# Three scratch tiles in idle PSUM banks, and some of SyncE's transfers issued by ScalarE

### Which function is being tuned?

```python
# tower: attention by hashes; each chunk of 64 sorted tokens sees itself and the chunk before it
buckets = argmax(concatenate([rot, -rot], -1), -1); order = argsort(buckets)
out = softmax(q k / sqrt(dh)) v        # per hash, mean over 4 hashes
...
# experts
s, idx = top_k(sub_scores, 8)                                   # two halves of 128 keys
all_scores = (s[:, :, 0, :, None] + s[:, :, 1, None, :]).reshape(-1, H, K * K)
all_idx = (idx[:, :, 0, :, None] * E + idx[:, :, 1, None, :]).reshape(-1, H, K * K)
best_s, best_pos = top_k(all_scores, 8)
indices = take_along_axis(all_idx, best_pos, axis=-1)
x = gelu(einsum('nd,nhkd->nhk', q_tok, w_down_embed[indices]))
out = einsum('nhk,nhkd->nd', x * softmax(best_s), w_up_embed[indices])
```

### What was edited?

`seen`, `pair_i` and `rot_max` leave SBUF and become views of the PSUM tensors `ps_pair[0]`, `ps_pair[1]` and `ps_wide[0]` and `[1]` (`rot_max` one for each tile). VectorE waits for the last exponential of the sequence before it writes `seen`, as the scores use the same bank. ScalarE issues both stores of the outputs and both copies of the side numbers to DRAM, and looks whether the side rows of both columns have landed; SyncE did its share of these before. The first round of ScalarE's loop is written out ahead of the loop.

```diff
-    side_safe = nc.dram_tensor("side_safe", (1, P), I32, kind="Internal").ap()
-    act_safe = nc.dram_tensor("act_safe", (1, P), I32, kind="Internal").ap()
+    side_safe = nc.dram_tensor("side_safe", (len(SIDES), P), I32, kind="Internal").ap()
...
-        rot_max = sb("rot_max", [P, ORDERS])
-        seen = sb("seen", [P, TILES, ORDERS, CHUNKS])
-        pair_i = sb("pair_i", [P, TILES * HEADS, CAND])
+        seen = ps_pair[0][:, 0:TILES * ORDERS * CHUNKS].rearrange("p (t o c) -> p t o c", t=TILES, o=ORDERS)
+        pair_i = ps_pair[1][:, 0:TILES * HEADS * CAND].rearrange("p (n c) -> p n c", c=CAND)
+        rot_max = [ps_wide[t][:, 0:ORDERS] for t in range(TILES)]
...
 SyncE
-            def store(it, t):
-                sp.wait_ge(out_ready.sem, out_ready.at(it, t + 1))
-                sp.dma_start(out[bass.ds(it * SEQ + t * P, P), :], out_rows[:, t, :]).then_inc(stored[t].sem, 16)
-            def save_numbers(it):
-                sp.wait_ge(index_ready[1].sem, index_ready[1].at(it, 1))
-                sp.dma_start(side_safe.rearrange("a p -> p a"), side_index[:, 1:2]).then_inc(side_saved.sem, 16)
             def fetch_numbers(it):
-                sp.wait_ge(side_saved.sem, side_saved.at(it, 16))
-                sp.dma_start(side_line, side_safe).then_inc(side_fetched.sem, 16)
+                sp.wait_ge(side_saved.sem, side_saved.at(it, side_saved.per))
+                sp.dma_start(side_line, side_safe[1:2, :]).then_inc(side_fetched.sem, 16)
-            def expert_here(it):
-                for here in side_part:
-                    sp.wait_ge(here.sem, here.at(it, here.per))
-                sp.sem_inc(side_here.sem, 1)
...
 ScalarE
             def save_numbers(it):
                 act.wait_ge(index_ready[1].sem, index_ready[1].at(it, 1))
-                act.dma_start(act_safe.rearrange("a p -> p a"), side_index[:, 0:1]).then_inc(act_saved.sem, 16)
+                for n in range(len(SIDES)):
+                    act.dma_start(side_safe[n:n + 1, :].rearrange("a p -> p a"), side_index[:, n:n + 1]).then_inc(side_saved.sem, 16)
             def fetch_numbers(it):
-                act.wait_ge(act_saved.sem, act_saved.at(it, 16))
-                act.dma_start(act_line, act_safe).then_inc(act_fetched.sem, 16)
+                act.wait_ge(side_saved.sem, side_saved.at(it, side_saved.per))
+                act.dma_start(act_line, side_safe[0:1, :]).then_inc(act_fetched.sem, 16)
+            def store(it, t):
+                act.wait_ge(out_ready.sem, out_ready.at(it, t + 1))
+                act.dma_start(out[bass.ds(it * SEQ + t * P, P), :], out_rows[:, t, :]).then_inc(stored[t].sem, 16)
             def expert_here(it):
-                for here in act_part:
+                for here in act_part + side_part:
                     act.wait_ge(here.sem, here.at(it, here.per))
                 act.sem_inc(act_here.sem, 1)
-            def head(it, tower=True):
+            def head(it, tower=True, previous=True):
                 scale_rows(0, it)
+                if previous:
+                    store(it - 1, 1)
                 bend(1, it)
...
                 if tower:
                     softmax(it + 1)
+                store(it, 0)
                 expert_rows(range(11, 15))
...
 VectorE
-                    step(dve.tensor_reduce(rot_max[:, :], rot_abs[:, t, :, :], AX_X, ALU.max))
+                    step(dve.tensor_reduce(rot_max[t], rot_abs[:, t, :, :], AX_X, ALU.max))
...
+                dve.wait_ge(weights_ready.sem, weights_ready.at(it, HEADS))
                 dve.tensor_tensor(seen[:, :, :, 1:CHUNKS], own[:, :, :, 1:CHUNKS], own[:, :, :, 0:CHUNKS - 1], ALU.add)
...
                     if (g, s) == SIDE_ACT:
                         dve.wait_ge(act_here.sem, act_here.at(it, 1))
-                    if (g, s) == SIDE_SP:
-                        dve.wait_ge(side_here.sem, side_here.at(it, 1))
```

More of the change, by code:

```diff
@@ L287, in build @@
         ids_fetched = sig("ids_fetched", 16)
-        side_saved = sig("side_saved", 16)
+        side_saved = sig("side_saved", 16 * len(SIDES))
         side_fetched = sig("side_fetched", 16)
         side_part = [sig(f"side_part{n}", 16 * IDS_AT_ONCE // 2) for n in range(2 * P // IDS_AT_ONCE)]
-        side_here = sig("side_here", 1)
-        act_saved = sig("act_saved", 16)
         act_fetched = sig("act_fetched", 16)
@@ L426, in expert_rows, with embeddings @@
                         sp.dma_start(side_bytes[first + n:first + n + 1, :], table_flat[:, bass.ds(number, ROW_BYTES)]).then_inc(here.sem, 16)
-            def expert_here(it):
-                for here in side_part:
-                    sp.wait_ge(here.sem, here.at(it, here.per))
-                sp.sem_inc(side_here.sem, 1)
             parts = range(P // IDS_AT_ONCE)
-            def embeddings(it, stores):
+            def embeddings(it):
                 sp.wait_ge(ids_fetched.sem, ids_fetched.at(it - GATHERED_FIRST, 16))
@@ L439, in embeddings @@
                 embed_rows(it, 0, parts)
-                if stores:
-                    store(it - 3, 1)
-                save_numbers(it - 2)
                 embed_rows(it, 1, parts[:2])
@@ L456, in side_column @@
                 expert_rows(it, parts[1:])
-                expert_here(it)
-                store(it, 0)
             sp.wait_ge(ids_clamped, 1)
@@ L465, in _ @@
             fetch_ids(2)
-            embeddings(2, False)
+            embeddings(2)
             with nc.Fori(1, batches - 2, engines=(mybir.EngineType.SP,), hint_back_edge=True) as i:
@@ L471, in _ @@
                 sp.sem_inc(sync_passed, 1)
-                embeddings(i + 2, True)
+                embeddings(i + 2)
             side_column(batches - 3)
-            store(batches - 3, 1)
             for it in (batches - 2, batches - 1):
-                save_numbers(it)
                 fetch_numbers(it)
                 side_column(it, wait_embeddings=False)
-                store(it, 1)
             for t in range(TILES):
@@ L1000, in _ @@
             tail(-1, groups=False)
-            with nc.Fori(0, batches - 2, engines=(mybir.EngineType.Activation,), hint_back_edge=True) as i:
+            head(0, previous=False)
+            tail(0)
+            with nc.Fori(1, batches - 2, engines=(mybir.EngineType.Activation,), hint_back_edge=True) as i:
                 head(i)
@@ L1007, in _ @@
             tail(batches - 1, tower=False, next_one=False)
+            store(batches - 1, 1)
         @block.vector
@@ L1154, in buckets @@
                     dve.wait_ge(abs_taken.sem, abs_taken.at(it, t + 1))
-                    step(dve.tensor_reduce(rot_max[:, :], rot_abs[:, t, :, :], AX_X, ALU.max))
+                    step(dve.tensor_reduce(rot_max[t], rot_abs[:, t, :, :], AX_X, ALU.max))
                     for o in quarters(ORDERS):
                         dve.tensor_tensor(rot_hit[:, o, :], rot_abs[:, t, o, :],
-                                          rot_max[:, o].unsqueeze(2).to_broadcast([P, ORDERS // 4, ROTS]), ALU.is_equal)
+                                          rot_max[t][:, o].unsqueeze(2).to_broadcast([P, ORDERS // 4, ROTS]), ALU.is_equal)
                     dve.drain()
```

### Where does the old version spend its time?

How to read it: one execution, slowest core, us unless ns; L and a number is a source line. 1 busy time by engine, 2 the same in 40 slices (tenths; PEclk the granted TensorE clock), 3 DMA queues, 4 the chain that set the end, 5 groups by cost and what they waited for, 6 DMA issues and landing times.

```text
span 10426.5 us, 189562 instructions
## 1 busy us (share of the span) xinstructions
PE 6605.0 (63%) x20174; PEld 3889.9 (37%) x20174; DVE 8234.4 (79%) x43175; ACT 3855.1 (37%) x10954; POOL 7769.9 (75%) x8077
## 2 busy tenths in 40 slices
PE   5666666666666666666666666666666666666664
PEld 3333333333334333333333333333333433333332
DVE  6878788787788888877887888878878788788784
ACT  1333333333343333333333334333334333333332
POOL 2777777777777777777777777777777777777777
PEclk6777777777777777777777777777777777777776
DMA  1444444444444444444444444434344444444443
GB/s 43 108 107 108 107 107 108 108 108 108 107 108 107 107 108 107 108 107 108 106 109 108 108 108 107 108 107 108 107 107 107 108 107 108 108 107 106 109 107 101
DMA packets 493239, 1102.60 MB, mean 106 GB/s; under 512 B 183023, under 2 KB 233646, under 8 KB 492270
## 3 DMA queue, kind: packets, MB, share of 16 engines
q0 software_dynamic: 387776, 1059.84, 41.2%
q1 hardware_dynamic: 78766, 26.26, 1.1%
q10 hardware_dynamic: 25728, 8.49, 0.4%
HBM read 1085.41 MB, written 8.52 MB: 105 GB/s over the span
## 4 chain that ended last, share of the span: by engine, by line
POOL 53%; issue 20%; DVE 11%; PE 10%; ACTq 3%; DMA 1%; DVEq 1%; ACT 1%; POOLq 0%; SPq 0%; PEldq 0%
POOL ring L512 53%; DVE half_i L1270 2%; ACTq L914 2%; PE ps_mix L723 2%; DVE half_s L1265 2%; DMA ring<-table,x_index 1%; DVE ring L1352 1%; PE ps_wide L643 1%; PE ps_wide L602 1%; PE ps_wide L569 1%; PE ps_wide L684 1%; PE ps_wide L576 1%; PE ps_pair L712 1%; ACTq L909 1%; DVEq L1013 1%
## 5 line engine op out<-in xcount | busy, mean ns | idle before, releaser
L512 POOL DMA_INDIRECT ring<-table,x_index x8064 | 7761.6, 962 | 2571.4 <-issue 2447.4
L723 PE MATMUL ps_mix<-ring,cst 128*128 128x512 f32 (+1 forms) x4096 | 2411.6, 746 | 1185.5 <-ACT ring L887 979.5
L887 ACT ACTIVATE ring<-ring,value 128x128 f32<-128x128 f32 x8064 | 2413.8, 387 | 855.7 <-DVE value L1359 647.5
L1352 DVE SCALAR_TENSOR_TENSOR ring<-ring,x_expert 128x128 f32<-128x128 f32 x8064 | 1796.6, 285 | 458.1 <-DMA ring<-table,x_index 453.3
L723 PEld LDWEIGHTS ps_mix<-ring,cst 128*128 128x128 f32 x4096 | 982.9, 249 | 2440.3 <-issue 1130.1
L563 PE MATMUL ps_tr<-cst,xhat 128*128 128x128 f32 x512 | 156.5, 403 | 1375.5 <-DVE xhat L1096 1375.3
L643 PE MATMUL ps_wide<-masked_v,weights 128*128 128x272 f32 x4096 | 951.6, 393 | 9.2 <-DVE ring L1074 9.2
L643 PEld LDWEIGHTS ps_wide<-masked_v,weights 128*128 128x128 f32 x4096 | 779.7, 190 | 199.8 <-issue 31.3
L882 ACT ACTIVATE gelu<-dot 128x16 f32<-128x16 f32 x512 | 108.4, 212 | 1609.2 <-DVE ring L1352 1529.7
L1352 DVE DVE_READ_ACCUMULATOR ring<-ring,x_expert 128x1 f32 x8064 | 638.9, 79 | 0.0
L563 PEld LDWEIGHTS ps_tr<-cst,xhat 128*128 128x128 f32 x512 | 70.6, 186 | 1505.0 <-DVE xhat L1096 1490.4
(11 more groups left out here) (216 smaller groups left out, 10288.3 us busy)
## 6 DMA issues: line engine op xcount, KB each, us to landing
emb_rows<-emb SPq DMA_DIRECT2D x15872, 0.5 KB
side_rows<-table ACTq DMA_DIRECT2D x8192, 1.0 KB
side_rows<-table SPq DMA_DIRECT2D x8192, 1.0 KB
ring<-table,x_index POOLq DMA_INDIRECT x8064
out<-out_rows SPq DMA_DIRECT2D x128, 64.0 KB
w_sb<-w POOLq DMA_DIRECT2D x2, 512.0 KB, 6.4
act_safe<-side_index ACTq DMA_DIRECT2D x64, 0.5 KB
ids_col<-act_safe ACTq DMA_DIRECT2D x64, 0.5 KB
```

Source lines behind the costliest of these rows:

```text
L512: pool.indirect_dma_start(out=ring[:, g % RING, s, :, :].rearrange("p a d -> p (a d)"), out_offset=None, in_=table, in_offset=bass.Indirec ...
L723: mm = pe.matmul(ps_mix[:, 0:k, :], ident, ring[:, g % RING, n:n + k, 1, :], start=(first and n == 0), stop=(g % (GROUPS // TILES) == GROU ...
L887: ins = act.activation(slot(g, s)[:, 1, :], slot(g, s)[:, 1, :], ACT.Copy, scale=value[:, g % RING, s:s + 1])
L1352: ins = dve.scalar_tensor_tensor(row, row, 1.0, x_expert[:, t, :], ALU.mult, ALU.mult, accum_out=dot[:, g % 2, s:s + 1])
```

### What were the times without the change?

| | |
|---|---|
| time, median of 3 runs | 10422.62 us (10421.24 to 10423.53) |
| the profiled execution, its own time | 10428.31 us |
| its span | 10426.5 us |
| VectorE (DVE) busy | 8234.4 us, 79% |
| GpSimd (POOL) busy | 7769.9 us, 75% |
| TensorE (PE) busy | 6605.0 us, 63% |
| ScalarE (ACT) busy | 3855.1 us, 37% |

### Did it help?

The kernel now needs 0.66% less time.

The changed kernel takes 10,353.08 us (median of 4 runs, 10,351.69 to 10,356.21) against 10,423.08 us before (4 runs): 70.0 us less, a ratio of 0.9934 with a 95% interval of 0.992 to 0.9948.

The account below looks back on a forecast made before the run. The prediction took GpSimd's gathers and the pauses ahead of them to bound the kernel. A gain of 75 us from shorter gathers, less about 10 us for ring slots, with zero for the moved transfers, gave 10,357 us, range 10,332 to 10,400 us.

Parts of the forecast that it names:

- GpSimd bounds the kernel and only a shorter gather moves the end: GpSimd: gathers 7,761.6 us plus pauses 2,447.4 us fill 10,209 of 10,426.5 us; only shorter gathers or GpSimd waits move the end.
- VectorE's durations stay and its new wait is met already: VectorE: its own durations should stay, and its new wait for the last exponential should be met already.
- the tiles bring 75 us: Gathers under VectorE's products: 0.65 us a sequence for `seen`, 0.52 us for `pair_i`, nothing counted for `rot_max`; 75 us in all.
- the work moved from SyncE to ScalarE counts zero: ScalarE: four more issues per sequence on an engine 37% busy, off GpSimd's path, counted as zero.
- 10 us go to ring slots not yet free: GpSimd: once quicker, it meets some ring slots not yet free; about 10 us taken off the gain.
- ScalarE, waiting for SyncE's rows, might stop the kernel: Strongest way to slower: ScalarE stopped 2 us per sequence, 128 us outweighing the 75, 10,475 us; chance of slower 0.05.

### Why was the prediction right, and where it was not?

The forecast was 10,357 us, within 10,332 to 10,400 us; measured were 10,353.08 us, 70.0 us less than before. The gain comes from GpSimd's gathers, which lost 69.6 us once VectorE's products read one operand from PSUM; it reaches the end only because the same change shortens SyncE's loop, which was as long as GpSimd's. The forecast had the first half and left out the second. Three of its terms were off and nearly cancelled, so that it came within 4 us is in part luck.

**That GpSimd bounds the kernel and only a shorter gather moves the end: right for the main cause, but GpSimd was not the only bound.** The gathers went from 7,761.6 to 7,692.0 us. The cause is the place of one operand: with only `seen` moved to PSUM, the gathers lost 44.6 us, and the product itself took the same time (431 ns after 433 ns). With only the transfers moved, the gathers stayed at 7,758.5 us and the time at 10,417.5 us beside 10,417.55 us before. The Trainium skill, on its page "SBUF — State Buffer", section "Who interferes with whom", says that a VectorE instruction with two inputs in SBUF contends with a GpSimd instruction that reads SBUF, and that one with at most one such input, outside the two-port modes, does not. The trace agrees, with 1.11 us for a gather under the old product with `seen` and 0.94 to 0.96 us under the new. The same section infers that such a product leaves the making of descriptors alone. The gather here also reads its row numbers from SBUF, and no run here shows which part of it is lengthened.

**That VectorE's durations stay and its new wait is met already: right.** The products with `seen` took 428 ns after 433 ns, and VectorE's idle time before it writes `seen` went from 4.8 to 10.8 us over all 64 sequences.

**That the tiles bring 75 us: 5 us too much, with two terms mis-sized.** It counted 0.65 us per sequence for `seen`, 42 us in all, 0.52 us for `pair_i`, 33 us, and nothing for `rot_max`. A gather beside which VectorE ran no product took 0.946 us on average, in both kernels. Beyond that, the gathers that overlap products with `seen` took 40.5 us too long before the change and 0.7 us after it; those beside products with `pair_i` 23.4 and 6.7 us; those beside products with `rot_max` 6.5 and 0.0 us. So `seen` was sized well, and `pair_i` at about twice what it gave: one gather read off at 1.20 us stood for all, while the 261 gathers that overlap these products took 1.04 us on average. `rot_max` was not nothing: in all four kernels that keep it in SBUF these gathers took 6.5 to 9.7 us too long, in all four that have it in PSUM no more than alone, within 0.2 us. The forecast had said that it might give some us. The rest of the 69.6 us, some 7 us, fell on gathers that overlap none of these products.

**That the work moved from SyncE to ScalarE counts zero: the step that failed.** By itself it does count zero (it is three issues and the look whether SyncE's rows have landed, not four issues). But it is what lets the gain through: with the three tiles in PSUM and SyncE's transfers left where they were, the kernel took 10,398.91 us, only 18.6 us less than the kernel before beside it (10,417.55 us), though its gathers were as short as in the changed kernel (7,692.7 us). SyncE's own loop of 384 row transfers, two stores, a copy and a look ran 159.67 us in the sequence read off, against 158.4 us that GpSimd then needed; VectorE waited 211.1 us for SyncE's look (8.5 us before), and GpSimd's waits for row numbers rose from 117.0 to 175.3 us. In the changed kernel SyncE has time left: it waits 4.6 us a sequence for VectorE. The forecast looked for the load on ScalarE, which took the work without harm, and did not ask how full SyncE was: the profile counts issuing as no work, so that a full SyncE has no busy share.

**That 10 us go to ring slots not yet free: wrong.** GpSimd's waits for slots were 7.0 us before and 2.7 us after. So the gain was put 5 us too high and then lowered by 10 us for nothing; by luck the sum fits better than its terms.

**That ScalarE, waiting for SyncE's rows, might stop the kernel: it did not.** With the look alone put back on SyncE the time was 10,355.85 us, the same within the noise.

### What carries over to other kernels?

Where GpSimd's gathers are the bound, look in the timeline at what VectorE does while a gather runs long, and take the mean of many such gathers, not one; an operand moved to an idle PSUM bank can be worth more than a shorter instruction. Before counting such a gain in full, measure the loop of every engine, those that only issue transfers too: from one issue to the same issue a round later, with its waits taken off; an engine that hardly waits in its loop may be a bound too, whatever its busy share. When two bounds lie close together, a part of a change that is worth nothing alone may be what the other part needs.

### What did the runs show of the hardware?

Issuing can fill an engine: with only the tiles moved to PSUM, a row transfer cost SyncE 23.20 / 64 = 0.36 us, 384 of them 143.95 us of its 159.67 us loop (48.67 + 48.89 + 23.20 + 23.19 us), whether a row had 512 or 1,024 bytes. Twenty-four more per sequence, in the changed kernel, made the loop 161.90 us and the kernel 10,528.37 us. The Trainium skill, "DMA: Bandwidth & Descriptors", section "Issuing engines are not separate DMA queues", says that issuing from several engines saves only the time that the issuing takes, usually small beside the transfer; here SyncE's time was what remained to be saved.

A gather under products with two SBUF operands grew by less than one product: 0.94 us became 1.11 us while sixteen products with `seen` ran back to back for 5.72 us, 0.36 us each. Whether it is slowed throughout, or waits once for the end of a product, no run here tells. Nor does every such gather grow: the 150 that overlapped products with `rot_max` and no other took 0.951 us on average with that tile in SBUF.

More of the same may be left. In the changed kernel the gathers still took 7,692.0 - 8,064 x 0.946 = 63.5 us more than if each ran as when VectorE runs no product, nearly all of it in gathers that overlap VectorE's other products. Whether any of that can be won was not run.
